# Order of the first turn's loads in a two-stage long convolution with generated filters

### What is the reference?

```python
def _implicit_filter(z, w1, b1, w2, b2, w3, b3, wo, freq, t, deltas):
    h = jnp.sin(freq * (z @ w1 + b1))
    h = jnp.sin(freq * (h @ w2 + b2))
    h = jnp.sin(freq * (h @ w3 + b3))
    h = h @ wo
    decay = jnp.exp(-t * jnp.abs(deltas))
    return h * decay
...
hx = _implicit_filter(z, Xw1, Xb1, Xw2, Xb2, Xw3, Xb3, Xwo, Xfreq, t, deltas)
hy = _implicit_filter(z, Yw1, Yb1, Yw2, Yb2, Yw3, Yb3, Ywo, Yfreq, t, deltas)
k = jnp.einsum('ijk,imk->ijmk', hx, hy)[0]
k = jnp.transpose(k, (2, 0, 1))
fft_size = 2 * L
k_f = jnp.fft.rfft2(k, s=(fft_size, fft_size)) / fft_size
u_f = jnp.fft.rfft2(x.astype(jnp.float32), s=(fft_size, fft_size))
y = jnp.fft.irfft2(u_f * k_f, s=(fft_size, fft_size))[..., :L, :L]
out = y + x * bias[:, None, None]
```

### What was edited?

Two turned loads are issued before SyncE waits for the filters; after it, filter loads, x loads and turned loads alternate. The set of loads is the same.

```diff
             for q in range(PAIRS // 2):
                 load_x(0, q)
+            load_side(0, 0)
+            load_side(0, 1)
             sp.wait_ge(rows_ready, 3)
             sp.dma_start(grev, grow[:, :]).then_inc(rows_stored, 16)
             sp.wait_ge(rows_stored, 16)
@@
             second = bass.AP(grev.tensor, C * GROW, [[1, P], [1, S]])
             sp.dma_start(t_stage[:, 0, 1, :], second).then_inc(t_landed[0], 16)
-            for c in range(1, TURN):
-                load_t(0, c)
-            for q in range(PAIRS // 2, PAIRS):
-                load_x(0, q)
-            for q in range(PAIRS):
-                if q // 2 in TURNED:
-                    load_side(0, q)
+            load_t(0, 1)
+            load_x(0, 4)
+            load_t(0, 2)
+            load_side(0, 2)
+            load_x(0, 5)
+            load_side(0, 3)
+            load_t(0, 3)
+            load_x(0, 6)
+            load_side(0, 4)
+            load_x(0, 7)
+            for q in range(5, PAIRS):
+                load_side(0, q)
```

### Where does the old version spend its time?

How to read it: one execution, slowest core, us unless ns; L and a number is a source line. 1 busy time by engine, 2 the same in 40 slices (tenths; PEclk the granted TensorE clock), 3 DMA queues, 4 the chain that set the end, 5 groups by cost and what they waited for, 6 DMA issues and landing times.

```text
span 593.0 us, 11738 instructions
## 1 busy us (share of the span) xinstructions
PE 582.2 (98%) x3800; PEld 521.9 (88%) x3801; DVE 474.6 (80%) x745; ACT 272.1 (46%) x521; POOL 0.2 (0%) x4
## 2 busy tenths in 40 slices
PE   8979999999999999999999999999999999999997
PEld 3769999999999999999999999999999999999996
DVE  5368888888888888888888888888888888888885
ACT  2325445444444554544544544444455454454451
POOL 0000000000000000000000000000000000000000
PEclk9989999999999999999999999999999999999999
DMA  4899999999999999999999999999999999999933
GB/s 170 255 411 407 390 395 378 391 391 391 384 398 383 385 385 392 379 397 392 393 378 395 382 385 398 384 390 385 382 385 397 396 386 386 389 382 388 407 160 142
DMA packets 73304, 218.86 MB, mean 369 GB/s; under 512 B 7376, under 2 KB 24016, under 8 KB 73296
## 3 DMA queue, kind: packets, MB, share of 16 engines
q1 hardware_dynamic: 73296, 218.76, 97.0%
HBM read 151.42 MB, written 67.31 MB: 369 GB/s over the span
## 4 chain that ended last, share of the span: by engine, by line
PE 94%; DMA 2%; SPq 1%; DVE 1%; issue 0%; ACT 0%; DVEq 0%
PE psz L226 19%; PE psy L261 15%; PE psy L263 15%; PE psy L262 15%; PE psz L225 10%; PE psz L223 10%; PE psz L224 10%; DMA x_side<-x_turned_dram 2%; SPq L143 1%; PE psy L204 1%; PE psz L217 0%; DMA filters_reversed<-grow 0%; DVE angle L352 0%; SPq L158 0%; DVE y_out L421 0%
## 5 line engine op out<-in xcount | busy, mean ns | idle before, releaser
L313 ACT CAST z_hi<-psz 128x512 fp32r<-128x512 f32 x256 | 150.2, 587 | 297.5 <-PE psz L226 297.5
L404 DVE TENSOR_TENSOR z_lo<-psz,z_hi 128x512 fp32r<-128x512 f32 x256 | 176.5, 690 | 82.3 <-ACT z_hi L313 82.2
L421 DVE SCALAR_TENSOR_TENSOR y_out<-x_side,bias_bc,psy 128x512 f32<-128x512 f32 x256 | 190.1, 743 | 21.6 <-DMA x_side<-x_turned_dram 6.8
L226 PE MATMUL psz<-t_raw,x_raw 128*128 128x128 f32 x1024 | 197.3, 274 | 0.0
L223 PE MATMUL psz<-t_hi,x_hi 128*128 128x256 f32 x512 | 176.0, 344 | 4.4 <-DVE x_lo L391 4.0
L261 PE MATMUL psy<-z_hi,t_hi 128*128 128x512 f32 x384 | 162.5, 423 | 0.0
L226 PEld LDWEIGHTS psz<-t_raw,x_raw 128*128 128x128 f32 x1024 | 159.3, 191 | 0.0
L263 PE MATMUL psy<-z_lo,t_hi 128*128 128x512 f32 x384 | 150.8, 393 | 0.0
L262 PE MATMUL psy<-z_hi,t_lo 128*128 128x512 f32 x384 | 150.1, 391 | 0.0
L225 PE MATMUL psz<-t_hi,x_lo 128*128 128x256 f32 x512 | 145.2, 284 | 0.0
L224 PE MATMUL psz<-t_lo,x_hi 128*128 128x256 f32 x512 | 144.4, 282 | 0.0
(11 more groups left out here) (27 smaller groups left out, 40.4 us busy)
## 6 DMA issues: line engine op xcount, KB each, us to landing
x_raw<-x_dram SPq DMA_DIRECT2D x128, 512.0 KB, 8.0
x_side<-x_turned_dram SPq DMA_DIRECT2D x128, 512.0 KB, 8.8
out_dram<-y_out SPq DMA_DIRECT2D x128, 512.0 KB, 7.2
t_stage<-filters_reversed SPq DMA_DIRECT2D x63, 256.0 KB, 8.5
nets<-networks SPq DMA_DIRECT2D x1, 258.0 KB, 2.7
t_stage<-filters_reversed SPq DMA_DIRECT2D x2, 128.0 KB, 3.7
filters_reversed<-grow SPq DMA_DIRECT2D x1, 192.0 KB, 1.9
decay_sb<-decay SPq DMA_DIRECT2D x1, 128.0 KB, 2.3
```

Of the source, the lines that this page charges most:

```text
L226: return pe.matmul(ps[:, 0:H], raw, t_raw[:, c, f, :], start=False, stop=True)
L313: nc.scalar.copy(z_hi[:, s, :, a, :], psz[:, s, a, :, :]).then_inc(z_hi_done, 1)
L404: nc.vector.tensor_tensor(z_lo[:, s, :, a, :], psz[:, s, a, :, :], z_hi[:, s, :, a, :].bitcast(F32), ALU.subtract).then_inc(z_lo_done, 1)
L421: nc.vector.scalar_tensor_tensor(out=y_out[:, q, a, :, :], in0=x_side[:, side_slot(q), a, :, :], scalar=scale, in1=psy[:, s, a, :, :], op0 ...
```

### What were the times without the change?

| | |
|---|---|
| median of 3 runs | 594.71 us (594.7 to 595.11) |
| the profiled execution's own time | 594.82 us |
| its span | 593.0 us |
| TensorE (PE) busy | 582.2 us, 98% |
| VectorE (DVE) busy | 474.6 us, 80% |
| ScalarE (ACT) busy | 272.1 us, 46% |
| mean granted TensorE clock | 0.997 |
| DMA | 218.86 MB, mean 369 GB/s |

### What did the forecast say?

The prediction took TensorE to bound the kernel from its first filter product on; 594.7 us less 4.0 us of stall and 1.7 us of clock gave 589.0 us, range 588.1 to 590.8 us.

### Did it help?

The edit saved 0.97% of the run time.

| | before | after |
|---|---|---|
| median of 5 runs | 594.71 us (594.42 to 595.42) | 589.23 us (589.11 to 590.09) |
| ratio | | 0.9903, 95% interval 0.9891 to 0.9915 |
| span of the profiled execution | 593.0 us | 587.4 us |
| PE busy | 582.2 us | 579.9 us |
| mean granted clock in the profiled execution | 0.997 | 0.999 |

What follows compares the result with a forecast made beforehand.

Steps and rivals of the forecast that it cites:

- The stall: TensorE's one long wait, for x_lo of the fourth x pair behind VectorE's late first y_out: 4.0 us, expected to go.
- The clock: Granted clock 0.81, 0.50 and 0.84 in three 2 us stretches from 36 us: 1.7 us lost, expected back.
- The early loads would have landed when the filter store goes out at 14.19 us: First two turned loads (1 MB), in the empty queue before SyncE's filter store, take about 2.6 us at 410 GB/s.
- loads still moving at the store: Rival at 14.19 us: some 3 us late start plus another 4 us stop, about 596 us; slower by over 0.2%: 0.02.
- No new wait: After the change TensorE gets no new wait anywhere and runs at full clock throughout.
- The margin of the later loads: Later pairs, each 4.4 us or so: 410 GB/s bring 1.8 MB against 1.7 MB needed, queue two turned loads ahead.

### Why was the prediction right?

The forecast was 589.0 us, in a range of 588.1 to 590.8, and the kernel took 589.23, against 594.71 before. The main cause of the gain is that one load no longer comes too late for its first reader. In the kernel before, the first turned x load was queued behind three filter loads and four straight x loads. VectorE's first y_out (the output step, with the bias term) waited 6.8 us for it, the x_lo split (the low part of a later x pair) behind that y_out started late, and TensorE stood 4.0 us for it. After the stop TensorE ran slowly: its granted clock over three stretches of 2 us was 0.81, 0.50 and 0.84, a loss of 1.7 us. With that load in time none of this is left: VectorE waits for no load, and TensorE neither stops nor slows there. With the two early loads alone the kernel took 589.4 us, and with the two loads moved ahead only behind the filters, next to the first whole filter load, 589.26 us. A kernel with only the first of the two moved was not run.

- **The stall, forecast at 4.0 us.** Right in kind, and about right in size. It can be seen without the clock's part: of 19 runs of the kernel before, the two with a mean granted clock of 1.000 took 592.7 and 592.95 us, on average 3.6 us above the 589.23 us of the kernel after. The kernel with the old load order and unused products in the wait, which kept the full clock there in its trace, took 593.2 us (median of 10), which is 3.8 and 3.9 us above the kernels with the two loads moved that ran beside it (589.4 and 589.26 us). A second trace with the old load order showed a stop of 3.4 us in place of 4.0: TensorE had started 0.63 us later there, and the load's reader started at about the same time.
- **The clock, forecast at 1.7 us.** Right for the median run, and shown apart from the stall: with the old load order and TensorE's first turn written out ahead of the loop, the kernel took 593.2 us with 16 unused products in the wait and 594.79 us without them, 1.6 us less. The forecast took it from the windows of the kernel before (2 us stretches at 0.81, 0.50 and 0.84). The Trainium skill, page "TensorE: Matmul & The Clock Gate", section "What's actually happening", says that the gate passes either half of the pulses or all of them, and half by default when TensorE has been idle. The traces agree: 0.50 in the whole stretch from 38 to 40 us, with 0.81 and 0.84 where the level changes inside a stretch.
- **The early loads would have landed when the filter store goes out at 14.19 us.** Wrong in the profiled execution, at no cost that can be shown. They were issued at 4.1 and 4.9 us, behind four straight x loads, and landed 10.5 and 10.9 us after that, at 14.6 and 15.8 us; the store went out at 14.28 us. The forecast had reckoned with 2.6 us for the two, their bytes at 410 GB/s; from issue to landing they took four times as long, with the loads ahead of them on the way. It had also named loads still moving at the store as a way to lose some 3 us at the start. The store then took 2.05 us against 1.86 us before, and the first product started 0.18 us later. Even that is within what the traces differ by: with the two early loads alone, the same DMAs in the same order up to the store, they landed at 12.6 and 13.8 us, the store took 1.87 us and the first product started 0.02 us later than before, and in the three experiments without early loads it started 0.24 to 0.63 us later.
- **No new wait.** Right for TensorE. VectorE's wait for the second filter tile grew from 0.2 to 0.9 us, and no product waited for it. TensorE is busy 200.00 of 200 us from 100 to 300 us before and after. The margin of the later loads held: in the run with the early loads alone, the third turned load is queued where the first had been too late, and it lands 2.1 us before its reader starts (33.6 against 35.76 us), since that reader comes two pairs later. In the kernel after it lands at 29.5 us and is read at 35.88 us.
- **What the alternation is for.** The forecast did not split the change. With the old order behind the filters and the two loads ahead of them, the time is the same within the runs' spread (589.4 against 589.23 us), so the alternation brings nothing once the two loads are early. With the two loads behind the first whole filter load the gain is whole too (589.26 us), but that is their place in the queue: the alternated loads stand behind them. The old order with the two loads in that place, and an alternated order with them further back, were not run. By the waits before, the reader could be 6.8 - 4.0 = 2.8 us late before TensorE stood.

The sum by the two profiled executions: 4.0 us of stall and 1.7 us of clock, less 0.18 us of later start, is 5.5 us. The medians differ by 594.71 - 589.23 = 5.5 us. That the two agree this closely, and that the forecast was off by 0.2 us only, is in part luck: another trace with the old order had a stop of 3.4 us, and runs of the kernel before differ by 3.5 us.

### What carries over to other kernels?

Order the first loads by when each is first read, counted along the engines' own order of work, and not by kind of tile: an operand of the last step can stop the first step of a later tile, because it is the same engine that does both in program order. A wait of VectorE costs only what is left after the slack of the engine that it feeds (here 2.8 of 6.8 us were free), but a stop of TensorE should be priced with the slow clock behind it: here 4.0 us of stop cost 5.7 us in the profiled execution, the clock included. If a stop can't be removed, products of an idle tile in it can buy back the clock's part (1.6 us here).

### What did the runs show that was not expected?

The clock's part is not the same in every run of one kernel. The 19 runs of the kernel before fall apart by their mean granted clock: two at 1.000 (592.7 and 592.95 us), twelve at 0.997 (median 594.5 us), one at 0.996 (594.37 us), four at 0.994 (595.39 to 596.22 us). Against the first two, the others are about 1.7 us and about 2.7 us longer. That these are different costs in clock of about the same stop is an inference, for only one run of that kernel was profiled. It is borne out by the profiled execution of the kernel with the old order and TensorE's first turn written out, which was one of the last kind: 596.0 us, with the clock at 0.50 from 36 us to about 42 us. The kernel after has no such stop, and its five runs lie within 1.0 us. The Trainium skill, page "TensorE: Matmul & The Clock Gate", section "What's actually happening", states that the number of slow matmuls of one kernel varies from run to run; it says so of a kernel's start, and the clocks of these runs point to the same after a stop in the middle. Two single runs of this kernel can therefore differ by 3.5 us, and its runs are better compared at the same mean granted clock. The mean has a limit: it is over the whole span, and in the profile of the kernel after the clock reads 0.64 from 585 us to the end, behind the last product, where it costs nothing.

The time that SyncE takes to issue a load also varies more than the forecast had reason to ask. In the kernel after, on SyncE's queue:

```profile
29.37 1.78 SPq L154 DMA_DIRECT2D out_dram<-y_out  x1
31.34 0.56 SPq L143 DMA_DIRECT2D x_raw<-x_dram  x1
32.00 2.57 SPq L149 DMA_DIRECT2D x_side<-x_turned_dram  x1
```

One issue takes 2.57 us here, while the same instruction took 0.42 us at 36.57 us in the kernel before. What sets it stays open. The DMA moved some 400 GB/s at both places, and the number of DMAs on the way does not explain it alone: by their issues and landings ten were on the way in the first case and eight in the second, and in the kernel before the issue of an x load at 21.3 us took 2.32 us with six on the way. No engine waits for a load after these issues in the kernel after.
